# Feed-forward layers of a hybrid attention network: hidden products grouped by four blocks, contraction one round behind

### What does this kernel compute?

```python
def _L2_ffn_ref(x, Wg, bg, W1, b1, W2, b2):   # the last layer is the same with its own weights
    TOP_K = 2
    xf = x.reshape(-1, D)                      # D = 64, E = 8 experts, hidden width 256
    gate_logits = xf @ Wg + bg
    top_w, top_i = jax.lax.top_k(gate_logits, TOP_K)
    top_w = jax.nn.softmax(top_w, axis=-1)
    w_dense = jnp.sum(jax.nn.one_hot(top_i, E, dtype=xf.dtype) * top_w[..., None], axis=1)
    out = jnp.zeros_like(xf)
    for e in range(E):
        h = jax.nn.gelu(xf @ W1[e] + b1[e], approximate=False)
        out = out + w_dense[:, e:e + 1] * (h @ W2[e] + b2[e])
    return out.reshape(B, L, D)

t = t + _L2_ffn_ref(_ln_t(t), ...)
```

### Which lines change?

Hidden products are made for four blocks in a row (one round), and then the contraction of the round before is made, with its gate product ahead of it. The PSUM banks are shared out anew: hidden products get three banks instead of two, and WBC has one instead of two. There are eight `ff_h` tiles instead of four. ScalarE's copies and bias additions and some of DVE's operations change places, and the marks at which the program of one layer passes to the next are moved to fit (cut here).

```diff
-        "h": [sb(f"ff_h{i}", [P, CH]) for i in range(4)],
+        "h": [sb(f"ff_h{i}", [P, CH]) for i in range(8)],
...
-    HP = [bank[0], bank[1]]
-    WBC = [bank[2], bank[3]]
+    HP = [bank[0], bank[1], bank[7]]
+    WBC, L = bank[2], bank[3]
     Y = [bank[4], bank[5]]
-    X, L = bank[6], bank[7]
+    X = bank[6]
+    GR = 2 * HB
...
+    def hidden_bank(i):
+
+        return 1 if i == NB - 1 else i % 3
...
-            wait(pe, "part", EP * c + g - 1)
-            nc.tensor.matmul(WBC[g % 2], sel[:, g, :], f["wt"][:, :], start=True, stop=True).then_inc(s_["wb"], 1)
+            wait(pe, "part", EP * c + g)
+            nc.tensor.matmul(WBC, sel[:, g, :], f["wt"][:, :], start=True, stop=True).then_inc(s_["wb"], 1)
 
         def hidden(c, p, i):
-            wait(pe, "gelu", NB * c + i - 1)
+            wait(pe, "gelu", NB * c + i - (1 if i in (1, NB - 1) else 2))
...
         def step(c, p):
             q = 1 - p
             main = live(c, NC)
-            for j in range(NB if main else 8):
+            for n in range(NB // GR if main else 1):
                 if main:
-                    hidden(c, p, j)
-                    if j == 1:
-                        transpose_gates(c)
-                    if j % 4 == 0 and j > 0:
-                        gates(c, j // 4 - 1)
-                if j == 1:
-                    if live(c - 1, NC):
-                        contract(c - 1, NB // 2 - 1)
-                elif main and j % 2:
-                    contract(c, j // 2 - 1)
-                if j == NB - 1:
-                    gates(c, EP - 1)
-                if j == 5 and live(c - 1, NC):
+                    for j in range(GR * n, GR * (n + 1)):
+                        hidden(c, p, j)
+                        yield c, j
+                b, g = (c, n - 1) if n else (c - 1, EP - 1)
+                if live(b, NC):
+                    gates(b, g)
+                    for m in range(HB * g, HB * (g + 1)):
+                        contract(b, m)
+                yield c, "c", n
+                if n == 0 and main:
+                    transpose_gates(c)
+                if n == (1 if main else 0) and live(c - 1, NC):
                     finish(c - 1, q)
                 if live(c + 1, NC):
-                    if j == 3:
+                    if n == 1:
                         transpose_x(c + 1, q)
-                    if j == 6:
+                    if n == 2:
                         logits(c + 1, q)
-                yield c, j
+            yield c
...
                 for j in range(NB):
                     wait(act, "h", NB * c + j + 1)
-                    wait(act, "y", NB * c + j - 3)
-                    nc.scalar.activation(f["h"][j % 4][:, :], HP[j % 2], ACT.Gelu,
+                    wait(act, "y", NB * c + j - 7)
+                    nc.scalar.activation(f["h"][j % 8][:, :], HP[hidden_bank(j)], ACT.Gelu,
                                          bias=b1[:, block_of(j):block_of(j) + 1]).then_inc(s_["gelu"], 1)
-                    if j == 1:
+                    if j == 5:
+                        if live(c - 1, NC):
+                            add_bias(c - 1, EP - 1)
                         gates_copy(c)
-                    if j == 2 and live(c - 1, NC):
-                        add_bias(c - 1, EP - 1)
-                    if j == 3 and live(c + 1, NC):
+                    if j == 9 and live(c + 1, NC):
                         high(c + 1, 1 - p)
-                    if j % 4 == 2 and j > 2:
-                        add_bias(c, j // 4 - 1)
+                    if j in (9, 13):
+                        add_bias(c, j // 4 - 2)
                     yield c, j
+                add_bias(c, EP - 2)
...
         def step(c, p):
...
             if leaving:
                 weigh(c - 1, q, EP - 1)
                 yield c, 0
-            if following:
-                low(c + 1, q)
+            if live(c + 2, NC):
+                norm(c + 2, p)
...
             if main:
                 weigh(c, p, 0)
             if following:
+                low(c + 1, q)
+            if main:
+                weigh(c, p, 1)
+                yield c, 1
+            if following:
                 choose_first(c + 1)
                 choose_second(c + 1)
             if main:
-                weigh(c, p, 1)
-                yield c, 1
-            if live(c + 2, NC):
-                norm(c + 2, p)
+                weigh(c, p, 2)
+                yield c, 2
             if following:
                 gate_weights(c + 1)
-            if main:
-                weigh(c, p, 2)
-                yield c, 2
```

More of the change, by code:

```diff
@@ L254, in _ @@
                 until(k, (B + 1, 2))
+                pe.wait_ge(qs["qc"][1], B)
                 until(f, (0, 2))
@@ L258, in _ @@
                 pe.wait_ge(sk["gc"], B)
-                pe.wait_ge(qs["qc"][1], B)
                 pe.wait_ge(sk["t"], B)
-                until(f, (NC - 1, 12))
+                until(f, (NC - 1, 13))
                 pe.wait_ge(ff["wtc"], NC)
                 until(b, 0)
-                until(f, (NC, 1))
+                until(f, (NC, "c", 0))
                 pe.wait_ge(ff["gelu"], NB * NC)
-                until(b, (1, "xt"))
+                until(b, 1)
                 finish(f)
                 pe.wait_ge(ff["t"], NC)
-                until(b, 1)
                 pe.wait_ge(ff["part"], EP * NC)
@@ L1370, in gates @@
                 wait(pe, "wtc", c + 1)
-            wait(pe, "part", EP * c + g - 1)
-            nc.tensor.matmul(WBC[g % 2], sel[:, g, :], f["wt"][:, :], start=True, stop=True).then_inc(s_["wb"], 1)
+            wait(pe, "part", EP * c + g)
+            nc.tensor.matmul(WBC, sel[:, g, :], f["wt"][:, :], start=True, stop=True).then_inc(s_["wb"], 1)
         def hidden(c, p, i):
-            wait(pe, "gelu", NB * c + i - 1)
+            wait(pe, "gelu", NB * c + i - (1 if i in (1, NB - 1) else 2))
             w = W(f"{tag}_1", block_of(i) * P, (block_of(i) + 1) * P)
-            nc.tensor.matmul(HP[i % 2], w, xh[p][:, :], start=True, stop=False)
-            nc.tensor.matmul(HP[i % 2], w, xl[p][:, :], start=False, stop=True).then_inc(s_["h"], 1)
+            nc.tensor.matmul(HP[hidden_bank(i)], w, xh[p][:, :], start=True, stop=False)
+            nc.tensor.matmul(HP[hidden_bank(i)], w, xl[p][:, :], start=False, stop=True).then_inc(s_["h"], 1)
         def contract(c, m):
@@ L1387, in contract @@
                 b = block_of(2 * m + u)
-                nc.tensor.matmul(Y[g % 2][u * C:(u + 1) * C, :], w2[:, b * C:(b + 1) * C], f["h"][(2 * m + u) % 4][:, :],
+                nc.tensor.matmul(Y[g % 2][u * C:(u + 1) * C, :], w2[:, b * C:(b + 1) * C], f["h"][(2 * m + u) % 8][:, :],
                                  start=(m % HB == 0), stop=(m % HB == HB - 1)).then_inc(s_["y"], 1)
@@ L1552, in weigh @@
                 wait(dve, "acc", (EP - 1) * c + g - 1)
-            nc.vector.tensor_tensor(o[:, :], WBC[g % 2], f["yb"][g % 2][:, :], ALU.mult).then_inc(s_["part"], 1)
+            nc.vector.tensor_tensor(o[:, :], WBC, f["yb"][g % 2][:, :], ALU.mult).then_inc(s_["part"], 1)
             if g > 0:
```

### What does the profiler show before the change?

How to read it: one execution, slowest core, us unless ns; L and a number is a source line. 1 busy time by engine, 2 the same in 40 slices (tenths; PEclk the granted TensorE clock), 3 DMA queues, 4 the chain that set the end, 5 groups by cost and what they waited for, 6 DMA issues and landing times.

```text
span 833.7 us, 14454 instructions
## 1 busy us (share of the span) xinstructions
PE 732.6 (88%) x4116; PEld 464.4 (56%) x4116; DVE 519.7 (62%) x1672; ACT 512.6 (61%) x1328; POOL 217.7 (26%) x405
## 2 busy tenths in 40 slices
PE   0628886798899999999799999997798799999997
PEld 0327775698666666665445455443588645555543
DVE  3588995486677778778545555543689245555542
ACT  0505552575588888888466666664477366666664
POOL 0062445100244443444311111102333011111100
PEclk9967885697799999999999999999799699999999
DMA  9600000000000000000000000000000000000000
GB/s 268 130 0 1 0 0 0 1 1 1 1 1 1 0 0 0 0 0 0 2 1 1 2 1 0 0 1 1 1 2 0 1 0 8 7 7 6 7 6 13
DMA packets 2115, 9.85 MB, mean 12 GB/s; under 512 B 276, under 2 KB 1432, under 8 KB 1560
## 3 DMA queue, kind: packets, MB, share of 16 engines
q1 hardware_dynamic: 2072, 9.34, 4.4%
HBM read 8.29 MB, written 1.05 MB: 11 GB/s over the span
## 4 chain that ended last, share of the span: by engine, by line
PE 69%; DVE 7%; issue 3%; ACT 2%; POOL 1%; POOLq 0%; DVEq 0%; ACTq 0%
PE psum L1388 16%; PE psum L1377 10%; PE psum L1077 8%; PE psum L1378 7%; PE psum L1090 7%; PE psum L895 3%; PE psum L1372 2%; PE psum L1396 2%; PE psum L1064 2%; DVE sa_sm L946 2%; PE psum L847 1%; PE psum L855 1%; PE psum L1135 1%; PE psum L1349 1%; PE psum L1128 1%
## 5 line engine op out<-in xcount | busy, mean ns | idle before, releaser
L1457 ACT ACTIVATE ff_h<-psum,par 128x512 f32<-128x512 f32 x256 | 174.3, 688 | 119.6 <-PE psum L1378 117.9
L1388 PE MATMUL psum<-ff_h,par 128*64 128x512 f32 x512 | 139.8, 625 | 0.1
L1164 ACT ACTIVATE l_pr<-psum,l_nm 128x256 f32<-128x256 f32 x256 | 118.1, 480 | 15.9 <-DVE l_nm L1196 15.8
L1377 PE MATMUL psum<-ff_xh,w_hl 128*128 128x512 f32 x256 | 115.5, 451 | 1.8 <-DVE T L976 1.2
L1378 PE MATMUL psum<-ff_xl,w_hl 128*128 128x512 f32 x256 | 102.0, 399 | 0.0
L1553 DVE TENSOR_TENSOR ff_part<-psum,ff_yb 128x512 f32<-128x512 f32 x48 | 33.2, 692 | 97.7 <-ACT ff_yb L1447 97.4
L1377 PEld LDWEIGHTS psum<-ff_xh,w_hl 128*128 128x128 f32 x256 | 48.9, 191 | 75.5 <-ACT ff_h L1457 65.7
L1193 DVE TENSOR_REDUCE l_sm<-psum 128x4 f32<-128x1024 f32 x64 | 78.2, 1222 | 19.6 <-PE psum L1077 18.5
L1077 PE MATMUL psum<-l_kk,l_qq 64*128 64x256 f32 x512 | 75.3, 414 | 1.3 <-ACT l_pr L1164 1.3
L1090 PE MATMUL psum<-l_pr,l_wz 128*64 128x256 f32 x512 | 69.7, 393 | 7.4 <-POOL l_wz L1255 7.4
L1613 POOL TENSOR_TENSOR ff_ex<-euler,ff_dm 128x4 f32<-128x4 f32 x16 | 16.1, 1008 | 207.1 <-DVE ff_dm L1485 207.1
(11 more groups left out here) (224 smaller groups left out, 1501.0 us busy)
## 6 DMA issues: line engine op xcount, KB each, us to landing
w_raw<-weights SPq DMA_DIRECT2D x2, 1508.0 KB, 27.2
xf<-x_feat SPq DMA_DIRECT2D x2, 1024.0 KB, 9.9
par<-small SPq DMA_DIRECT2D x1, 1312.0 KB
T<-x_tok SPq DMA_DIRECT2D x1, 1024.0 KB, 16.8
out<-T SPq DMA_DIRECT2D x8, 128.0 KB, 1.8
con<-consts SPq DMA_DIRECT2D x1, 499.5 KB
w_raw<-weights SPq DMA_DIRECT2D x2, 96.0 KB
vm<-vmem SPq DMA_DIRECT2D x1, 2.0 KB
```

What stands on the lines that cost most here:

```text
L1164: last = nc.scalar.activation(pr[c][:, u, :], unit(c % 2, u), ACT.Exp, bias=nm[c][:, u:u + 1], scale=SCALE, accum_out=z[c][:, u:u + 1])
L1377: nc.tensor.matmul(HP[i % 2], w, xh[p][:, :], start=True, stop=False)
L1388: nc.tensor.matmul(Y[g % 2][u * C:(u + 1) * C, :], w2[:, b * C:(b + 1) * C], f["h"][(2 * m + u) % 4][:, :], start=(m % HB == 0), stop=(m % ...
L1457: nc.scalar.activation(f["h"][j % 4][:, :], HP[j % 2], ACT.Gelu, bias=b1[:, block_of(j):block_of(j) + 1]).then_inc(s_["gelu"], 1)
```

### How fast was the old version?

| what | value |
| --- | --- |
| time before, median of 3 | 837.51 us (835.6 to 840.47) |
| profiled execution: own time, span | 835.46 us, 833.7 us |
| PE (TensorE) busy, share of the span | 732.6 us, 88% |
| DVE (VectorE) busy | 519.7 us, 62% |
| ACT (ScalarE) busy | 512.6 us, 61% |
| POOL (GpSimd) busy | 217.7 us, 26% |
| granted TensorE clock, mean over the span | 0.923 |

### Faster or slower?

The kernel now needs 8.1% more time.

| | before | after |
| --- | --- | --- |
| time, median | 837.74 us | 903.97 us |
| profiled execution: span | 833.7 us | 899.8 us |
| PE busy | 732.6 us, 88% | 731.9 us, 81% |

The changed kernel is slower: the ratio of the mean times is 1.0813, with a 95% interval of 1.0722 to 1.0903. Each median is that of four executions. TensorE is busy for the same time in a span that is 66.1 us longer, so the change added waiting and no work.

The account below looks back on a forecast made before the run. TensorE was taken to set the pace in the feed-forward stretches. A stall of 4.8 us less 0.8 to 1.4 us saved gave 3.4 to 4.0 us a chunk, about +60 us over 16 chunks: 898 us (866 to 932).

Parts of the forecast that it names:

- a chain over three engines: Gate product waits for DVE's weighting of round n-2, which needs ScalarE's yb, made only after round n's second Gelu.
- The distance from a round's first product to its gate product: Feed-forward round: summed from Gelu, bias, weighting and hand-over times to about 3.5 us.
- the first round escapes: First round of each chunk: no standstill, as its bias precedes the chunk's first Gelu.
- The stall: TensorE stands still 1.4 us in the second and fourth rounds, 2.0 us in the third: 4.8 us a chunk.
- the time at which TensorE is through with its four products: TensorE finishes a round's four blocks after about 0.43 + 7 x 0.24 = 2.1 us.
- The third round's copy: ScalarE's copy of the next xh, queued ahead of the bias, makes the third round's standstill 2.0 us.
- The saving by fewer switches: Four blocks in a row halve TensorE's switches: 0.19 to 0.35 us, four times a chunk, 0.8 to 1.4 us.
- The net: Stall less saving: 3.4 to 4.0 us lost a chunk, about +60 us over 16 chunks.
- The clock: Idle time on TensorE may also cost clock, stretching the range upwards; no size given.
- the lost bank is the whole cause: Rival for the run with two gate banks: time goes back to 830 to 842 us; no chance given.

### Why was the prediction right on the time, and where its terms were off?

The prediction was 898 us (866 to 932), slower; the measured time is 903.97 us. Its mechanism was right, one of its two terms was too large and the other did not come, and that these two cancelled was luck. A round is four blocks of hidden products, followed by the gate product and the contraction of the round before; a chunk has four rounds.

**The main cause** is a chain over three engines that the change makes: the gate product waits for the vector engine's weighting of the round before the last, because the gate products now have a single PSUM bank; the weighting waits for the bias; and the bias stands in ScalarE's queue behind two Gelus of the current round. With only the bias moved ahead of those Gelus the kernel took 842.22 us instead of 903.97; with the bias one Gelu earlier it took 870.3 us. TensorE's idle time right before the gate products was 0.0 us before the change and 55.5 us after.

**The distance from a round's first product to its gate product** was forecast at 3.5 us for the second and fourth round, as a sum of durations from the old trace, and measured at 3.54 and 3.47 us. For the third round, with one copy more in ScalarE's queue (that of the next chunk's input), it was put at 4.1 us and measured 3.86 us. That the first round escapes was right (2.16 us).

**The stall**, the part of this distance in which TensorE stands still, was sized at 4.8 us a chunk. Against a run in which the bias stands ahead of the Gelus and the copy of the gate weights one Gelu earlier (834.33 us, 20.69 us a chunk), the changed kernel loses 4.05 us (24.74 us a chunk): 1.41 us in the second round (forecast 1.4), 1.80 in the third (2.0) and 0.83 in the fourth (1.4). What was wrong is the time at which TensorE is through with its four products: 2.1 us was assumed for every round, but the fourth round needs 2.64 us even with no gate wait, since its last product waits for a Gelu. The third round's copy was also counted too long: the bias starts 0.47 us behind its start, not 0.58.

**The saving by fewer switches** between hidden products and contraction, forecast at 0.8 to 1.4 us a chunk, did not come in a steady chunk, and this term failed. The prediction assumed 0.43 us for the first product after a contraction and 0.24 us for all seven passes behind it. The trace has a second slow pass in each round, of 0.42 us in the first: the fourth product reuses the bank of the first and waits for its Gelu, so its weights are not loaded ahead. Four products took 2 x (0.43 + 0.23 + 0.24 + 0.23) = 2.26 us before and take 0.43 + 0.42 + 6 passes of 0.23 to 0.24 = 2.24 us in the first round. The contraction of four blocks does shrink, from 2 x 1.01 to 1.87 us, which is 0.6 us a chunk; the fourth round's last product gives that back with its wait of 0.42 us and a first pass of 0.50 us behind it. With all gate waits removed a steady chunk took 20.69 us, against 20.64 us before the change; in that run some 0.1 to 0.3 us a chunk also went to a wait for the gate weights that the vector engine makes.

**The net** of 3.4 to 4.0 us a chunk was thus close to the measured 4.10 us (24.74 less 20.64) because a stall that was too large by 0.75 us and a saving that was not there cancelled.

**The clock** was named as what stretches the range upwards. In three of the 14 distances between neighbouring chunks it fell to its lower level after the pause of 1.63 to 1.64 us in the third round; these took 26.39, 26.38 and 28.33 us instead of 24.74, together 6.9 us of the 66.1 us by which the span grew. This was in no term of the sum. In all four kernels in which the stall was shorter (the bias moved, or a second gate bank) the clock is 1.00 from 440 to 560 us and from 720 to 810 us, where the three falls had been, so the loss of clock went away with the longest pauses; it was not undone by itself.

**Neither ingredient makes the whole loss alone.** With two gate banks and the bias still late the kernel took 859.73 us: the late bias then costs through two other waits, the copy of the gate weights (13.5 us of TensorE's idle time) and the next chunk's gate weights, which the vector engine finishes later (9.8 us). With one bank and the early bias it took 842.22 us, and 834.33 us with the copy of the gate weights moved as well, against 836.85 us before the change: in that order the single bank costs nothing. That the lost bank is the whole cause was a rival, and these runs speak against it.

### What carries over to other kernels?

When a buffer loses its second copy, write down who frees it and where that engine's releasing work stands in its queue: here a bias two places too late in ScalarE's queue cost 62 us of 904, though ScalarE was busy for only half of the time (25.03 of 50 us in the stretch from 450 us). When products are grouped to save switches, check the buffers for the last of the group too: a product that waits for its bank also loses the early load of its weights (here a pass of 0.42 us instead of 0.24), and the saving with it. And when a net forecast fits, check its terms one by one, since two errors can cancel.

### What did the runs show of the hardware?

A product whose bank is late costs more than its wait: its weights are then loaded in the open, so that in the first round the pass after the waiting load took 0.42 us in the chain against 0.24 us for a pass behind another product, with no idle time shown between matmuls.

TensorE's clock fell in the middle of a steady loop though no pause in it was longer than 1.72 us. Pauses of 1.2 us, of 1.6 us, and of 0.4 and 0.7 us in the second, third and fourth round of a chunk were followed by a fall in three of 14 chunk distances, each time behind the third round's pause, to a granted clock of 0.50 for some 3 to 7 us, while in the others the same pauses left it at 1.00. In the Trainium skill, "TensorE: Matmul & The Clock Gate", section "A second HAM failure mode: psum-queue depth-cycling", frequent short idle gaps between groups of matmuls, in a kernel that cycles through PSUM banks, make the clock swing between half and full rate. The trace agrees in those three chunks, with 0.50 against 1.00 and 2.99 us against 1.94 us for the same contraction.
